# An eight-core audio tower: finer pieces of TensorE's work, new orders of four engines, and more stand-in products

### What does this kernel compute?

```python
h = tok(x)                                    # 64 sequences of 375 x 64, four tanh layers, a 15-tap
                                              # convolution of stride 2: 188 tokens a sequence
h = h + attn0(layernorm(h))                   # causal, 32 heads of 2
h = h + moe(layernorm(h))                     # gates, 16 experts, top 2 per token, then a layernorm
h = h + attn1(layernorm(h))                   # 8 heads of 8
h = h + ffn(layernorm(h))

# _L0_ffn_ref
topk_vals, topk_idx = jax.lax.top_k(gate_logits, K)
topk_w = jax.nn.softmax(topk_vals, axis=-1)
h = jax.nn.relu(jnp.einsum('bsh,ehf->bsef', x, w1) + b1)
expert_out = jnp.einsum('bsef,efh->bseh', h, w2) + b2
...
# _L1_attn_ref: k_val = int(188 * 0.3) = 56 of 188 scores are kept in every row
attn = jnp.einsum('bhnd,bhmd->bhnm', q, k) * scale
_, top_idx = jax.lax.top_k(attn, k_val)
mask = mask.at[bi, hi, ni, top_idx].set(0.0)
attn = jax.nn.softmax(attn + mask, axis=-1)
out = jnp.einsum('bhnm,bhmd->bhnd', attn, v)
...
# _L1_ffn_ref: weights by wr, half of the tokens (less one) go through a gelu layer
_, idx = jax.lax.top_k(weights, k)
h = jax.nn.gelu(jnp.einsum('bkd,dh->bkh', sel, w1) + b1)
processed = jnp.zeros_like(x).at[batch_idx, sel_idx].set(y)
return processed + x
```

### What was edited?

Three things are changed together. First, three kinds of steps on TensorE are cut in two, each part with a count of its own: a step of attention 0 into scores (`as`) and weighted values (`av`), a step of the experts into the product up (`xu`) and two products down (`xd`), and a step of the values into the transposes (`val`) and the product with v (`vw`). The products themselves stay as they were. Second, the orders of all four engines and `FILLS` are laid anew; the pieces of VectorE's choice number 1,248 in both. Third, the stand-ins: those of 256 columns (`idle`) go from 835 to 1,804, those of 128 columns (`busy`) from 398 to 224, and both can now go to any of the eight PSUM banks. Counted along `PE_ORDER`, of the `idle` ones 177 stood ahead of the first score of attention 1 (`score:0.0`) and 174 do now; from `score:1.0` to `y1T:2` there were 241 and are 868; from `y1T:2` to the last transpose (`val:3.15`) 223 and 503.

```diff
@@ the steps whose ends are counted
-PE_ATTEND = [x for n in range(18) for x in ([f"sc{n}"] if n < 16 else []) + ([f"pv{n - 2}"] if n >= 2 else [])]
+PE_ATTEND, PE_WEIGHED = [f"sc{n}" for n in range(16)], [f"pv{n}" for n in range(16)]
 ACT_ATTEND = [f"ex{n}" for n in range(16)]
...
-PE_EXPERTS = [x for e in range(E + 2) for x in ([f"z{e}"] if e < E else []) + ([f"o{e - 3}", f"o{e - 2}"] if e > 2 and e % 2 else [])]
+PE_UPS, PE_DOWNS = [f"z{e}" for e in range(E)], [f"o{e}" for e in range(E)]
...
-VALUE_STEPS = 2 * CHUNKS + 1
-PE_VALUES = [x for k in range(CHUNKS + 1) for x in ([f"pv{k - 1}"] if k else []) + ([f"pt0_{k}", f"pt1_{k}"] if k < CHUNKS else [])]
+PE_TURNED, PE_VALUES = [f"pt{m}_{k}" for k in range(CHUNKS) for m in range(2)], [f"pv{k}" for k in range(CHUNKS)]
...
@@ PE_ORDER
-idle:3.3 tok:0.0 idle:3.8 tok:0.1 idle:3.8 tok:0.2 idle:3.14 tok:0.3 wc:0.0 tok:0.4 idle:3.8 tok:0.5 idle:3.43 wc:0.1
-idle:3.2 tok:0.12 idle:3.6 tok:0.13 idle:3.13 tok:1.0 idle:3.8 tok:1.1 v0:0 idle:3.16 tok:1.2 idle:3.20 tok:1.3
-idle:3.8 tok:1.4 idle:3.4 rows:0.0 rows:0.1 rows:0.2 idle:3.4 rows:0.3 a:0.0 a:0.1 rows:0.4 rows:0.5 tok:1.5 a:0.2
-a:0.3 rows:0.6 a:0.4 a:0.5 rows:0.7 a:0.6 a:0.7 tok:1.12 a:0.8 tok:1.13 a:0.9 tok:2.0 a:0.10 y0T:0 tok:2.1 a:0.11
-yn0T:0 tok:2.2 proj0:0 a:0.12 a:0.13 tok:2.3 hn1T:0 a:0.14 gate:0 a:0.15 a:0.16 a:0.17 idle:3.6 gT:0 idle:3.6 x:0.0
-y0T:1 x:0.1 tok:2.4 yn0T:1 x:0.2 proj0:1 x:0.3 x:0.4 tok:2.5 x:0.5 x:0.6 x:0.7 x:0.8 rows:1.0 x:0.9 x:0.10 hn1T:1
...
-val:2.0 idle:3.54 hn2T:4 idle:3.9 val:2.1 qk1:4 idle:3.97 val:2.2 idle:3.8 val:2.3 idle:3.26 heads:3 score:3.0 val:2.4
-score:3.1 score:3.2 val:2.5 val:2.6 score:3.3 score:3.4 val:2.7 val:2.8 score:3.5 val:2.9 val:2.10 val:2.11 val:2.12
-score:3.6 val:2.13 val:2.14 val:2.15 val:2.16 y1T:2 score:3.7 yn1T:2 proj1:2 v1:3 spread:0 idle:3.23 h3T:2 idle:3.7
-route:2 ffz0:2 idle:3.27 ffz1:2 idle:3.13 ffo:2 spread:1 ffT:2 idle:3.7 val:3.0 idle:3.8 val:3.1 idle:3.7 val:3.2
-idle:3.16 val:3.3 idle:3.7 val:3.4 idle:3.8 val:3.5 idle:3.7 val:3.6 idle:3.8 val:3.7 idle:3.7 val:3.8 idle:3.8
-val:3.9 idle:3.9 val:3.10 spread:2 val:3.11 idle:3.38 val:3.12 idle:3.8 val:3.13 idle:3.7 val:3.14 idle:3.8 val:3.15
-idle:3.7 val:3.16 idle:3.7 y1T:3 idle:3.3 yn1T:3 idle:3.6 proj1:3 idle:3.36 h3T:3 idle:3.7 route:3 ffz0:3 ffz1:3
-spread:3 ffo:3 ffT:3
+idle:3.20 tok:0.0 idle:3.6 tok:0.1 idle:3.7 tok:0.2 idle:3.12 tok:0.3 tok:0.4 wc:0.0 idle:3.4 tok:0.5 idle:3.41
+tok:0.12 idle:3.5 tok:0.13 idle:3.12 tok:1.0 wc:0.1 tok:1.1 v0:0 idle:3.14 tok:1.2 idle:3.18 tok:1.3 idle:3.7 tok:1.4
+rows:0.0 rows:0.1 rows:0.2 idle:3.4 as:0.0 tok:1.5 rows:0.3 as:0.1 rows:0.4 av:0.0 as:0.2 as:0.3 av:0.1 rows:0.5
+as:0.4 av:0.2 rows:0.6 as:0.5 av:0.3 av:0.4 tok:1.12 as:0.6 as:0.7 av:0.5 tok:1.13 rows:0.7 av:0.6 av:0.7 tok:2.0
+idle:3.1 y0T:0 as:0.8 as:0.9 yn0T:0 tok:2.1 proj0:0 av:0.8 as:0.10 as:0.11 av:0.9 idle:6.2 hn1T:0 as:0.12 as:0.13
+av:0.10 gate:0 av:0.11 tok:2.2 av:0.12 as:0.14 av:0.13 as:0.15 tok:2.3 gT:0 av:0.14 av:0.15 tok:2.4 xu:0.0 xu:0.1
...
+val:2.0 idle:3.21 val:2.1 idle:3.95 heads:3 idle:5.19 score:3.0 vw:2.0 score:3.1 val:2.2 idle:5.7 val:2.3 idle:5.1
+score:3.2 idle:5.25 vw:2.1 val:2.4 score:3.3 idle:5.4 val:2.5 idle:5.16 vw:2.2 val:2.6 idle:5.7 val:2.7 idle:1.7
+vw:2.3 val:2.8 score:3.4 idle:5.4 val:2.9 idle:5.7 vw:2.4 val:2.10 idle:3.7 val:2.11 idle:3.7 vw:2.5 score:3.5
+idle:5.8 score:3.6 val:2.12 idle:5.8 val:2.13 idle:5.17 vw:2.6 val:2.14 score:3.7 idle:5.4 val:2.15 idle:5.7 vw:2.7
+idle:5.50 y1T:2 idle:5.7 yn1T:2 idle:5.4 v1:3 idle:6.2 proj1:2 idle:7.72 h3T:2 idle:3.11 route:2 idle:3.13 spread:0
+idle:3.9 ffz0:2 idle:3.2 ffz1:2 idle:3.19 ffo:2 idle:3.16 ffT:2 idle:3.12 val:3.0 idle:3.7 val:3.1 idle:3.10 vw:3.0
+idle:3.4 val:3.2 idle:3.10 spread:1 idle:3.8 val:3.3 idle:3.9 vw:3.1 idle:3.5 val:3.4 idle:3.13 val:3.5 idle:3.11
+vw:3.2 idle:3.4 val:3.6 idle:3.12 val:3.7 idle:3.69 vw:3.3 idle:3.8 spread:2 idle:3.8 val:3.8 idle:3.84 val:3.9
+idle:3.11 vw:3.4 idle:3.4 val:3.10 idle:3.7 val:3.11 idle:3.7 vw:3.5 val:3.12 idle:3.7 val:3.13 idle:3.7 vw:3.6
+idle:3.24 val:3.14 idle:3.7 val:3.15 idle:3.7 vw:3.7 idle:3.8 y1T:3 idle:3.4 yn1T:3 idle:3.6 proj1:3 idle:3.33 h3T:3
+idle:3.7 route:3 idle:3.2 ffz0:3 idle:3.4 ffz1:3 idle:3.8 spread:3 idle:1.6 ffo:3 idle:1.7 ffT:3
...
@@ DVE_ORDER (ACT_ORDER and POOL_ORDER are laid anew in the same manner)
-nt:0 sc:0 ng:0 fk:0 frow:0.1 frow:0.3 frow:0.5 nt:1 lc:0.0 frow:0.7 lc:0.1 yn:0 sc:1 h1:0 ng:1 lg:0 G:0 yn:1 h1:1 nt:2
-lg:1 G:1 mx:0 nh:0 fq:0 mx:1 max:0.0 sc:2 nh:1 max:0.1 max:0.2 fq:1 max:0.3 max:0.4 ng:2 yn:2 max:0.5 max:0.6 h1:2
-lg:2 G:2 nt:3 max:0.7 sc:3 mx:2 ng:3 nh:2 yn:3 max:1.0 max:1.1 h1:3 lg:3 max:1.2 max:1.3 G:3 max:1.4 max:1.5 max:1.6
...
+nt:0 sc:0 ng:0 fk:0 frow:0.1 frow:0.3 nt:1 frow:0.5 lc:0.0 lc:0.1 frow:0.7 yn:0 h1:0 sc:1 ng:1 lg:0 G:0 yn:1 h1:1 nt:2
+lg:1 G:1 mx:0 nh:0 fq:0 mx:1 max:0.0 nh:1 sc:2 fq:1 max:0.1 max:0.2 max:0.3 max:0.4 ng:2 max:0.5 max:0.6 max:0.7 yn:2
+h1:2 lg:2 G:2 nt:3 sc:3 mx:2 ng:3 nh:2 yn:3 max:1.0 max:1.1 max:1.2 h1:3 max:1.3 lg:3 G:3 max:1.4 max:1.5 max:1.6 ba:0
...
@@ FILLS
-    0, 0, 0, 0, 0, 0, 0, 0, 0, 0, 0, 0, 0, 0, 0, 0, 0, 0, 0, 0, 0, 0, 0, 0, 0, 0, 0, 0, 0, 0, 5, 1, 0, 1, 6, 1, 1, 0,
-    1, 0, 0, 1, 3, 1, 1, 1, 0, 22, 0, 20, 1, 0, 0, 4, 9, 1, 0, 12, 1, 1, 1, 1, 0, 1, 1, 0, 1, 61, 1, 10, 1, 0, 0, 31,
...
-    17, 16, 92, 1, 15, 10, 1, 0, 0, 0, 157
+    0, 0, 0, 0, 0, 0, 0, 0, 0, 0, 0, 0, 0, 0, 0, 0, 0, 0, 0, 0, 0, 0, 0, 0, 0, 0, 0, 0, 0, 0, 8, 12, 1, 1, 0, 1, 1, 0,
+    1, 1, 1, 1, 1, 1, 0, 0, 0, 13, 0, 3, 2, 3, 1, 1, 9, 8, 1, 0, 7, 0, 0, 0, 0, 0, 0, 0, 0, 0, 74, 1, 10, 1, 0, 28, 1,
...
+    6, 37, 1, 13, 0, 14, 1, 0, 0, 191, 0
@@ -865,14 +879,7 @@
                                          e0[:, n % 2, c, T:UNIT], start=False, stop=(m == 7), skip_group_check=True)
                     last.then_inc(*pe_f.step(f"pv{n}"))
 
-                def step(n):
-
-                    if n < 16:
-                        scores(n)
-                    if n >= 2:
-                        values(n - 2)
-
-                return step
+                return scores, values
 
             def y0T(n):
 
@@ -971,17 +978,14 @@
                     pe.matmul(ps_y[r:r + D, c], w2e[:, e, :], hp[:, e % RING, c], start=(e == 1), stop=(e >= E - 2),
                               skip_group_check=True).then_inc(*pe_f.step(f"o{e}"))
 
-                def step(e):
-
-                    if e < E:
-                        up(e)
-                    if e > 2 and e % 2:
-                        for late in (e - 3, e - 2):
-                            pe.wait_ge(*pool_f.of(f"hp{late}", n))
-                        down(e - 3)
-                        down(e - 2)
-
-                return step
+                def downs(e):
+
+                    for late in (e, e + 1):
+                        pe.wait_ge(*pool_f.of(f"hp{late}", n))
+                    down(e)
+                    down(e + 1)
+
+                return up, downs
 
             def moe_T(n):
 
@@ -1113,9 +1117,7 @@
             def values1(i, n):
 
                 k, m = n // 2, n % 2
-                if m == 0 and k:
-                    weighed1(i, k - 1)
-                if m == 0 and k < CHUNKS:
+                if m == 0:
                     if (i, k) == (PAIRS - 1, CHUNKS - 1):
                         pe.wait_ge(*dve_last.of("t2", 0))
                     else:
@@ -1127,7 +1129,7 @@
                         if i == 0:
                             pe.wait_ge(*act_a.of("zTc6", 2))
                     turned1(k, 0).then_inc(*pe_b.step(f"pt0_{k}"))
-                elif m:
+                else:
                     pe.wait_ge(*act_b.of(f"pc0_{k}", i))
                     turned1(k, 1).then_inc(*pe_b.step(f"pt1_{k}"))
 
@@ -1237,17 +1239,21 @@
                     last = pe.transpose(ps_u[0:TP, P * t:P * t + P], ffo[:, TP * t:TP * t + TP], ident[:])
                 last.then_inc(*pe_b.step("ffT"))
 
+            def any_bank(b):
+
+                return bank(b) if b < 4 else (ps_v, ps_x, ps_y, ps_u)[b - 4]
+
             def stand_in(b, many):
 
 
                 for _ in range(many):
-                    pe.matmul(bank(b)[:, 0:STAND_IN], still[:, 0:P], still[:], start=True, stop=True)
-
-            def stand_by(_, many):
+                    pe.matmul(any_bank(b)[:, 0:STAND_IN], still[:, 0:P], still[:], start=True, stop=True)
+
+            def stand_by(b, many):
 
 
                 for _ in range(many):
-                    pe.matmul(ps_y[:, 3 * P:4 * P], still[:, 0:P], still[:, 0:P], start=False, stop=False, skip_group_check=True)
+                    pe.matmul(any_bank(b)[:, 3 * P:4 * P], still[:, 0:P], still[:, 0:P], start=False, stop=False, skip_group_check=True)
 
             def scored(i):
 
@@ -1256,7 +1262,8 @@
             pe.wait_ge(still_known, 1)
             attended = [attention0(i) for i in range(PAIRS)]
             mixed = [experts(n) for n in range(PAIRS + 1)]
```

(64 more changed lines are left out.)

77 lines of the change are left out of this document (52 added, 25 removed), and 6 rows, old and new, of the table FILLS.

### What does the profiler show before the change?

The page is one execution under the profiler, slowest core; times in us unless marked ns, Lnnn a source line. Parts: engine busy times, 40 slices in busy tenths (PEclk is TensorE's granted clock), DMA queues, the critical chain, the costliest instruction groups (busy, mean ns, idle before and its releaser), DMA issues.

```text
span 590.5 us, 17157 instructions; the slowest of 8 cores (585.4 to 590.5 us)
## 1 busy us (share of the span) xinstructions
PE 507.1 (86%) x4909; PEld 339.1 (57%) x4909; DVE 498.9 (84%) x2474; ACT 400.2 (68%) x1008; POOL 179.6 (30%) x230
## 2 busy tenths in 40 slices
...
## 3 DMA queue, kind: packets, MB, share of 16 engines
...
...
## 4 chain that ended last, share of the span: by engine, by line
PE 33%; DVE 27%; issue 22%; ACT 9%; SPq 3%; DMA 3%; POOL 2%; DVEq 0%; ACTq 0%; POOLq 0%
DVE w_s L2241 13%; DVE m L2236 8%; PE ps_s L1244 7%; PE ps_s L957 4%; SPq L683 3%; PE ps_y L971 2%; DMA hg<-gT 2%; DVE m L2224 2%; PE ps_vx L1151 2%; PE ps_s L832 2%; PE ps_y L860 1%; PE ps_s L841 1%; POOL hp L1735 1%; ACT e L1402 1%; PE ps_u L1137 1%
## 5 line engine op out<-in xcount | busy, mean ns | idle before, releaser
L2241 DVE MATCH_REPLACE8 w_s<-m,w_s 128x188 f32<-128x188 f32 x672 | 219.7, 334 | 0.0
L2236 DVE MAX8 m<-w_s 128x8 f32<-128x188 f32 x576 | 165.9, 337 | 0.3 <-DVE qk0s L1956 0.2
L1244 PE MATMUL ps_s<-still 128*128 128x256 bf16 x835 | 107.1, 282 | 1.6 <-DVE still L1873 1.6
L1735 POOL TENSOR_TENSOR hp<-hr,hg 128x376 f32<-128x376 f32 (+1 forms) x80 | 65.6, 830 | 92.4 <-ACT hr L1439 51.0
L1244 PEld LDWEIGHTS ps_s<-still 128*128 128x128 bf16 x835 | 83.1, 101 | 17.3 <-issue 5.3
L1402 ACT ACTIVATE e<-ps_s 128x992 f32<-128x992 f32 x64 | 62.7, 996 | 3.6 <-PE ps_y L864 2.8
L1740 POOL TENSOR_TENSOR e_s<-e_s,w_s 128x564 f32<-128x564 f32 x31 | 42.7, 1379 | 67.5 <-ACT w_s L1530 67.5
L957 PE MATMUL ps_s<-hn1T,pack_up 128*128 128x376 f32 (+1 forms) x160 | 60.2, 474 | 1.1 <-ACT gT L1430 0.9
L2241 DVE MATCH_VALUE_LOAD w_s<-m,w_s 128x8 f32 x672 | 50.1, 75 | 4.3 <-ACT e_s L1518 4.1
L1538 ACT COPY pt<-ps_u 128x380 f32<-128x380 f32 x64 | 30.1, 470 | 34.5 <-PE ps_u L1139 34.3
L1439 ACT ACTIVATE hr<-ps_s,pack_down 128x376 f32<-128x376 f32 (+1 forms) x80 | 39.0, 510 | 12.8 <-PE ps_s L957 11.0
...
## 6 DMA issues: line engine op xcount, KB each, us to landing
...
```

What stands on the lines that cost most here:

```text
L1244: pe.matmul(bank(b)[:, 0:STAND_IN], still[:, 0:P], still[:], start=True, stop=True)
L1735: pool.tensor_tensor(hp[:, e % RING, c], hr[:, e % RING, c], hg[:, q, c], ALU.mult).then_inc(*pool_f.step(f"hp{e}"))
L2236: dve.max(m8[:, k, t, :], w_s[:, k, t, :]).then_inc(*dve_t.step(f"k{k}r{r}m{t}"))
L2241: dve.match_replace(w_s[:, k, t, :], m8[:, k, t, :], w_s[:, k, t, :], NEG)\
```

### How long did it take before?

| | value |
|---|---|
| time, median of three runs | 593.77 us (592.92 to 596.66) |
| profiled execution: span of the slowest core | 590.5 us |
| VectorE (DVE) busy | 498.9 us, 84% |
| TensorE (PE) busy | 507.1 us, 86% |
| ScalarE (ACT) busy | 400.2 us, 68% |
| GpSimd (POOL) busy | 179.6 us, 30% |
| TensorE's granted clock, mean of the slowest core | 0.891 |

### What was expected?

VectorE was taken to bound the kernel from about 130 us, the first pair's chain before that. Savings of 2, 2 and 1 us, together about 4 to 5, less a little for late steps, gave 589.5 us, range 578 to 605.

### What happened to the run time?

The kernel now needs 1.7% more time.

The changed kernel takes 604.17 us (602.11 to 607.49) beside 594.56 us of the kernel before, a ratio of 1.0173 with a 95% interval of 1.0138 to 1.0208: slower by 1.7%. The prediction said 589.5 us.

What follows compares the result with a forecast made beforehand.

Steps and rivals of the forecast that it cites:

- VectorE bounds the kernel from about 130 us: From about 130 us on VectorE sets the time, busy 58.29, 57.92 and 59.95 us of three 60 us stretches; work unchanged.
- The clock rises: TensorE's clock, 0.80, 0.75 and 0.67 in three stretches, mostly rises; at 1.0 its 507 us shrink by about 55.
- TensorE is busy about 564 us of 590: Whole kernel: 507 us plus 112 us of stand-ins, less about 55 by clock; 26 us left, mostly late.
- a little of the win lost to steps that stand behind stand-ins: On TensorE's strictly ordered list, some steps come late behind stand-ins; a small loss, given no figure.
- The strongest way to a loss: Clock rises too little: TensorE needs 619 us, VectorE waits at chain steps, about 612 us; slower by over 1% got 0.26.
- The new orders win 4 to 5 us: Over the whole kernel, new orders and finer pieces save VectorE idle time, about 4 to 5 us together.
- 2 in the middle: In the three 60 us stretches VectorE idles 1.7, 2.1 and 0.05 us; perhaps 2 us of it is won.
- 2 ahead of the choice: In the first 130 us, finer pieces let TensorE go on, winning some 2 us.
- 1 in the last layer at a higher clock: In the last layer, a higher clock wins 1 us.
- the sum: TensorE's whole-kernel account: 969 more and 174 fewer stand-ins add 112 us to 507 of 590, fitting only if the clock rises.

### Why was the prediction wrong?

**The main cause.** Two fixed blocks of stand-ins (the products of zeros that nobody reads), 69 and 84 of them among the values of the last pair, cost about 8.4 us of the 10 us that the kernel lost: with these two left out it took 595.74 us, against 604.17 us with them and 593.9 us for the kernel before. They run for 7.7 and 9.3 us while transposes stand behind them in TensorE's list. ScalarE copies each transpose out before it may do the last masked exponential, which stands behind those copies in its list; so VectorE, whose last piece of the choice ended at 563.2 us, stood still for 7.1 us ahead of its last subtraction, against at most 1.6 us before. With the blocks out that wait is 0.6 us (at most 1.5 on any core).

About half of the 17.0 us of the blocks cost nothing: without them TensorE waits 1.6 and 6.9 us at the same places for copies of ScalarE. Those come late for a reason of their own: in ScalarE's list an exponential for which it waits 9.9 us for VectorE stands ahead of them, both with the blocks and without. In the list of the kernel before it stood three transposes later. So the blocks were too long for the room that ScalarE's new order left; whether they would have cost less behind the old order was not run, nor was either block left out alone.

**The rest.** Small blocks in the last stage cost 2.5 us more. With a block of 24 ahead of the last chunk cut to 4, and 27 stand-ins between the last products left out as well, the kernel took 593.19 us, which cannot be told from the kernel before (ratio 0.9981, interval 0.9959 to 1.0002). In the traces the last subtraction is then followed by 27.1 us to the end of the kernel, as before (27.2), where it was 30.3 us with them.

**Point by point.**

- *VectorE bounds the kernel from about 130 us, and its work stays the same.* Right up to the last piece of the choice. Its busy time went from 498.9 to 501.2 us.
- *The clock rises and TensorE is busy about 564 us of 590, with 26 us left, most of it late in the kernel, which fits.* The clock went to 1.00 in the three stretches of 60 us where it had been 0.80, 0.75 and 0.67 (from 240, 360 and 480 us), and TensorE was busy for 573 us: right in the main. The conclusion drawn from it was the step that failed. A sum over the whole span says nothing of where the room lies, and it did not lie late: of the 150 us from 420 to 570 us TensorE was idle for 1.1 us. In the 30 us from 540 us it was busy for all 30, and that is where VectorE's last step hangs on its list. The forecast spoke of "a little of the win lost to steps that stand behind stand-ins"; that term was 8.4 + 2.5 us, larger than the whole win.
- *The strongest way to a loss is a clock that does not rise: 612 us, as VectorE waits for late steps of TensorE.* The loss came at full clock. The way was right (the list is in strict order, so a late step makes VectorE wait), its cause was the length of the blocks and not the clock. What was missed is that this goes by way of ScalarE: its last exponential lies behind copies of TensorE's results.
- *The new orders win 4 to 5 us: 2 in the middle, 2 ahead of the choice, 1 in the last layer at a higher clock.* Ahead of the choice they won more than forecast: its first replacement began at 124.4 to 129.0 us on the eight cores, against 129.8 to 132.0 before. But the choice then took 434 to 435 us from the first replacement to the last on every core, against 428 to 432 us, so the middle gave back about 4 us instead of winning 2. On the slowest cores VectorE was busy for 423.4 us of that and idle for 10.6, against 421.0 and 9.0 before; it now waits 3.9 us for the scores that it takes the first maxima of, against 1.4. In the last layer the higher clock won nothing: with the stand-ins between its last products these took 7.9 us, and without them 6.4 us, though one of them then ran 1.53 us instead of 0.86. With the harmful blocks out the kernel was level with the one before: what the orders win ahead of the choice they lose in it.
- *The stand-ins are worth their room in the middle.* Not put in so many words, but the sum leans on it, and for these orders it holds. With the 256-column ones thinned evenly to the numbers of the kernel before it took 605.76 us, with the clock at 0.72 in one stretch and VectorE idle for 8.6 us of 60 there; with none from the second pair's scores to the last transposes 623.5 us, at 0.53 to 0.54. This fits orders that need the clock. The kernel before, with other orders, lived with 0.67 at VectorE busy 59.95 of 60 us. The Trainium skill, in "TensorE: Matmul & The Clock Gate", Part 1, says that the clock is set by how busy TensorE has been recently; the traces agree, with 1.00 where TensorE is busy for 59.44 of 60 us and 0.54 where it is busy for 27.05.

What stays open: whether the longer middle (434 against 430 us) is due to the other stand-ins, to the split pieces or to the orders was not separated; the two large blocks are not the reason, as it is 434 us without them too. And the thinned kernels change clock and room together, so that the loss is the clock's is argued from the clocks, the idle TensorE and VectorE's waits, not shown by a kernel that changed the clock alone.
